# A two-layer decoder on one core: first loads issued a stage ahead, an output product in another bank, later sums, nine-block experts

### What does this kernel compute?

```python
# x: 32 x 112 x 256, ctx_1024: 32 x 375 x 256
# L0_attn: gated linear attention, 8 heads
q, k = elu(x @ Wq.T + bq), elu(x @ Wk.T + bk)
u, v = silu(x @ Wu.T + bu), silu(x @ Wv.T + bv)
out = ((q @ k.T) * causal) @ v
out = (u * rms_norm(out, scale)) @ Wo.T + bo
# L0_xattn: q, k, v from x and ctx (256 wide, 16 heads), softmax over the
#           queries (axis=1), then @ Wo + bo
# L0_ffn: causal attention, then a mixture of 8 experts, the best 2 of each row,
#         3584 rows x 2, at most cap = 1120 rows for each expert
exp_in = padded_tokens.reshape(8, 1120, 256)
act = gelu(einsum('ech,ehf->ecf', exp_in, moe_w1))      # f = 1024
exp_out = einsum('ecf,efh->ech', act, moe_w2)
moe = zeros.at[padded_ids].add(exp_out * padded_probs)
# L1_attn: gated recurrence with ternary weights
# L1_xattn: kv = ctx @ Wkv (1024 wide); k = softmax(k, axis=rows);
#           context = k^T v for each head: depends on ctx alone
# L1_ffn: int8 projection
x = x + each of the six, applied to layernorm(x)
```

### What was edited?

Five things. The weights and the first context rows of cross-attention are loaded in linear attention (`CrossLoads`). The side work's weights and its first context rows are loaded ahead of the stage that uses them: for `dispatch` in causal attention, for `combine` in `experts`, for the gated recurrence in `combine`. In linear attention the output product goes to `ps_t`, so the values no longer wait until the residual of the item before has been read out of `ps_v`. In `dispatch` the routing's product on TensorE comes behind the side work's key step, two steps later; in `combine` the sums of VectorE come behind the side work, two steps later, and `bn_aggr` is called with them. An expert's 1120 rows are nine blocks (eight of 128 and one of 96) in three units of three, where they were ten of 112 in five units of two; each hidden chunk has a bank of its own out of three, in place of two chunks to a bank out of four, and each output block has its own bank.

```diff
...
+            following.load(sp)
...
-                    last = nc.vector.scalar_tensor_tensor(x, ps_v[0:S, b * D:(b + 1) * D], rr[:, b:b + 1],
+                    last = nc.vector.scalar_tensor_tensor(x, ps_t[0:S, b * D:(b + 1) * D], rr[:, b:b + 1],
...
+                if later(k):
+                    pe.wait_ge(x2_done[p], k)
...
             def values(k, p):
                 pe.wait_ge(xnT_done, item(k, p) + 1)
-                if not (isinstance(k, int) and item(k, p) == 0):
-                    pe.wait_ge(x2_done[1 - p], k + p)
+                after(k, p, pe, vb_done)
...
+                pe.wait_ge(xnT_done, item(k, p) + 1)
                 for b in range(2):
                     for i in range(DC):
-                        last = nc.tensor.matmul(ps_v[0:S, b * D:(b + 1) * D], gT[:, i, b * S:(b + 1) * S],
+                        last = nc.tensor.matmul(ps_t[0:S, b * D:(b + 1) * D], gT[:, i, b * S:(b + 1) * S],
...
+class CrossLoads:
...
+    def rows(self, sp, b, p):
+        sp.dma_start(self.ct[:, p], self.ctx[b].rearrange("(c t) n -> t c n", c=TC)).then_inc(self.ready[p], 16)
+
+    def load(self, sp):
+
+        w, loaded = self.w, self.weights
+        for m in "qkvo":
+            sp.dma_start(self.wt[m][:], w["W" + m].rearrange("(c p) n -> p c n", p=P)).then_inc(loaded, 16)
+        for m in "qk":
+            sp.dma_start(self.bias[m][:], w["b" + m].rearrange("(c p) -> p c", p=P), allow_slow_non_contiguous=True).then_inc(loaded, 16)
+        sp.dma_start(self.bv[:], w["bv"].rearrange("(a n) -> a n", a=1).to_broadcast([TN, D])).then_inc(loaded, 16)
+        sp.dma_start(self.bo[:], w["bo"].rearrange("(a n) -> a n", a=1).to_broadcast([S, D])).then_inc(loaded, 16)
+        for p in range(2):
+            self.rows(sp, p, p)
...
-            for m in "qkvo":
-                sp.dma_start(wt[m][:], w["W" + m].rearrange("(c p) n -> p c n", p=P)).then_inc(weights, 16)
-            for m in "qk":
-                sp.dma_start(bias[m][:], w["b" + m].rearrange("(c p) -> p c", p=P),
-                             allow_slow_non_contiguous=True).then_inc(weights, 16)
-            sp.dma_start(bv[:], w["bv"].rearrange("(a n) -> a n", a=1).to_broadcast([TN, D])).then_inc(weights, 16)
-            sp.dma_start(bo[:], w["bo"].rearrange("(a n) -> a n", a=1).to_broadcast([S, D])).then_inc(weights, 16)
-
             def load(k, p):
                 if later(k):
                     sp.wait_ge(t_done, n(k, p) - 1)
-                sp.dma_start(ct[:, p], ctx[n(k, p)].rearrange("(c t) n -> t c n", c=TC)).then_inc(c_ready[p], 16)
+                    loads.rows(sp, n(k, p), p)
...
+            side.load(sp)
+            side.fetch_first(sp)
...
+    def fetch_first(self, eng):
+
+        for p in range(self.ring()):
+            self.fetch(eng)(0, p)
+
+    def fetch(self, eng, since=0):
         def fn(k, p):
+            if isinstance(k, int) and self.n(k, p) < since:
+                return
             self.after(k, p, eng, self.b_made if self.wide else self.t_made, 2, self.ring())
...
-def dispatch(nc, lg, rows, slots, gates, of_batch, xin, w, w1s, w2s, ternary, keys, count, c):
+def dispatch(nc, lg, rows, slots, gates, of_batch, xin, w, w1s, w2s, ternary, side, c):
...
-        side = Beside(keys, own, "di_ck_", True, 0, count, count)
+        side.open(own)
+        count = side.count
...
-            side.load(sp)
...
-            pipeline(pe, count, [(offsets, 0), (side.key(pe, 0, 1, 2, 3), 2), (side.gathered(pe), 3), (side.exps_t(pe, 0, 1, 2), 2),
+            pipeline(pe, count, [(side.key(pe, 0, 1, 2, 3), 2), (offsets, 2), (side.gathered(pe), 3), (side.exps_t(pe, 0, 1, 2), 2),
                                  (side.transposed(pe), 1), (side.weighted(pe), 3), (totals, 0)], count)
...
-                                  (side.copy_b(act), 3), (side.fetch(act), 0), (side.copy_e(act, 0, 1, 2), 2), (side.copy_t(act), 1), (side.put(act), 4)], count)
+                                  (side.copy_b(act), 3), (side.fetch(act, side.ring()), 0), (side.copy_e(act, 0, 1, 2), 2), (side.copy_t(act), 1),
+                                  (side.put(act), 4)], count)
...
-    R2 = 2 * S
-    PER = CAP // R2
+def experts(nc, xin, yout, w1, w2, w1s, w2s, ln_w, ln_b, side, c):
+
+
+
+    BL = 3
+    R = BL * P
+    PER = -(-CAP // R)
+    LAST = CAP - (PER * BL - 1) * P
     FC = F // P
+    HB = 3
     UN = NE * PER
...
-        xr = sb("xr", [S, 2, 2, D])
-        xT = sb("xT", [P, 2, DC, R2])
-        hT = sb("hT", [P, 2, FC, R2])
-        y = sb("y", [S, 2, 2, D])
-        ps_t = pb("t")
-        ps_h = [pb(f"h{i}") for i in range(4)]
-        ps_y = [pb(f"y{i}") for i in range(2)]
+        xr = sb("xr", [P, 2, BL, D])
+        xT = sb("xT", [P, 2, DC, R])
+        hT = sb("hT", [P, 2, FC, R])
+        y = sb("y", [P, 2, BL, D])
+        ps_t = [pb(f"t{i}") for i in range(DC)]
+        ps_h = [pb(f"h{i}") for i in range(HB)]
+        ps_y = [pb(f"y{i}") for i in range(BL)]
...
+        def rows_of(p, b):
+
+            return LAST if p % PER == PER - 1 and b == BL - 1 else P
+
+        def count(p):
+            return (BL - 1) * P + rows_of(p, BL - 1)
+
+        def at(a, k, p, b, blocks):
+
+            first = 2 * CAP * k + CAP * (p // PER) + R * (p % PER) + P * b
+            many = P if blocks > 1 else rows_of(p, b)
+            return a[bass.ds(first, blocks * many)].rearrange("(b s) n -> s b n", s=many)
...
+            def fetch_beside(k, p):
...
+                if p < side.ring() and not later(k):
+                    side.fetch(sp)(0, p)
...
-                    sp.wait_ge(m2_done, n(k, p) - PER)
+                    sp.wait_ge(m2_done, BL * (n(k, p) - PER))
...
-                sp.dma_start(xr[:, p % 2], rows(xin)[n(k, p)]).then_inc(x_ready[p % 2], 16)
+                sp.dma_start(xr[:, p % 2, 0:BL - 1], at(xin, k, p, 0, BL - 1)).then_inc(x_ready[p % 2], 16)
+                sp.dma_start(xr[0:rows_of(p, BL - 1), p % 2, BL - 1:BL], at(xin, k, p, BL - 1, 1)).then_inc(x_ready[p % 2], 16)
             def store(k, p):
-                sp.wait_ge(y_done, n(k, p) + 1)
-                sp.dma_start(rows(yout)[n(k, p)], y[:, p % 2]).then_inc(y_stored[p % 2], 16)
-
-            pipeline(sp, UN, [(store, 3), (load, 0)], U)
+                sp.wait_ge(y_done, BL * n(k, p) + BL - 1)
+                sp.dma_start(at(yout, k, p, 0, BL - 1), y[:, p % 2, 0:BL - 1]).then_inc(y_stored[p % 2], 16)
+                sp.wait_ge(y_done, BL * n(k, p) + BL)
+                sp.dma_start(at(yout, k, p, BL - 1, 1), y[0:rows_of(p, BL - 1), p % 2, BL - 1:BL]).then_inc(y_stored[p % 2], 16)
+
+            pipeline(sp, UN, [(store, 3), (load, 0), (fetch_beside, 2)], U)
             for s in y_stored:
-                sp.wait_ge(s, 16 * (UN // 2))
+                sp.wait_ge(s, 32 * (UN // 2))
...
         @block.tensor
         def _(pe):
             def transposed(k, p):
-                pe.wait_ge(x_ready[p % 2], 16 * (turn(k, p) + 1))
+                pe.wait_ge(x_ready[p % 2], 32 * (turn(k, p) + 1))
                 after(k, p, pe, xT_done)
                 for i in range(DC):
-                    for b in range(2):
-                        last = nc.tensor.transpose(ps_t[:, i * R2 + b * S:i * R2 + (b + 1) * S],
-                                                   xr[:, p % 2, b, i * P:(i + 1) * P], c["ident"][0:S, 0:S])
+                    for b in range(BL):
+                        r = rows_of(p, b)
+                        last = nc.tensor.transpose(ps_t[i][:, b * P:b * P + r], xr[0:r, p % 2, b, i * P:(i + 1) * P], c["ident"][0:r, 0:r])
                 last.then_inc(t_done, 1)
             def up(k, p):
                 pe.wait_ge(xT_done, n(k, p) + 1)
                 if p % PER == 0 and later(k):
                     pe.wait_ge(w_ready[p // PER], 32 * k)
-                for h in range(4):
-                    after(k, p, pe, g_done[h])
-                    for j in range(2):
-                        f = 2 * h + j
-                        for i in range(DC):
-                            last = nc.tensor.matmul(ps_h[h][:, j * R2:(j + 1) * R2], w1s[:, p // PER, i, f * P:(f + 1) * P],
-                                                    xT[:, p % 2, i], start=i == 0, stop=i == DC - 1)
-                    last.then_inc(h_done[h], 1)
+                for f in range(FC):
+                    if not (isinstance(k, int) and FC * n(k, p) + f < HB):
+                        pe.wait_ge(g_done, FC * n(k, p) + f - HB + 1)
+                    for i in range(DC):
+                        last = nc.tensor.matmul(ps_h[(FC * p + f) % HB][:, 0:count(p)], w1s[:, p // PER, i, f * P:(f + 1) * P],
+                                                xT[:, p % 2, i, 0:count(p)], start=i == 0, stop=i == DC - 1)
+                    last.then_inc(h_done, 1)
             def down(k, p):
-                after(k, p, pe, y_done, 2)
-                for b in range(2):
+                for b in range(BL):
+                    r = rows_of(p, b)
```

(119 more changed lines are left out.)

13 lines of the change are left out of this document (4 added, 9 removed).

### Where does the old version spend its time?

The page is one execution under the profiler, slowest core; times in us unless marked ns, Lnnn a source line. Parts: engine busy times, 40 slices in busy tenths (PEclk is TensorE's granted clock), DMA queues, the critical chain, the costliest instruction groups (busy, mean ns, idle before and its releaser), DMA issues. The chain is left out here.

```text
span 2898.8 us, 46615 instructions
## 1 busy us (share of the span) xinstructions
PE 2404.2 (83%) x15636; PEld 1764.5 (61%) x15636; DVE 1769.0 (61%) x4318; ACT 1326.8 (46%) x3308; POOL 836.8 (29%) x777
## 2 busy tenths in 40 slices
PE   4777699999995899698999999778687878647774
PEld 3555456666664677467898999645455555425553
DVE  6666688888885888540000000065689999957884
ACT  1222167777774445342222222133456666535663
POOL 1000056666663444430000000170111212114553
PEclk9999899999998999799999999889899999968996
DMA  3000010100102301611121211340100000010001
GB/s 75 1 0 0 25 35 28 33 29 29 33 24 84 128 32 40 175 68 35 61 68 61 67 61 61 77 132 24 28 22 15 22 15 14 6 36 19 19 16 51
DMA packets 135221, 126.87 MB, mean 44 GB/s; under 512 B 44720, under 2 KB 126455, under 8 KB 134184
## 3 DMA queue, kind: packets, MB, share of 16 engines
q1 hardware_dynamic: 120936, 104.02, 12.1%
q0 software_dynamic: 5760, 12.87, 1.5%
q10 hardware_dynamic: 8384, 8.24, 0.9%
HBM read 82.30 MB, written 40.95 MB: 43 GB/s over the span
## 5 line engine op out<-in xcount | busy, mean ns | idle before, releaser
L1949 DVE COPY ex_y<-ex_ps_y 112x512 f32<-112x512 f32 x40 | 27.7, 691 | 519.2 <-PE ex_ps_y L1916 519.2
L1916 PE MATMUL ex_ps_y<-moe_w,ex_hT 128*112 128x256 f32 x1280 | 282.9, 379 | 0.0
L1938 ACT ACTIVATE ex_hT<-ex_ps_h 128x448 f32<-128x448 f32 x160 | 86.9, 543 | 408.0 <-PE ex_ps_h L1906 408.0
L876 ACT ACTIVATE ca_es<-ca_scores,ca_nm 125x112 f32<-125x112 f32 x1024 | 257.3, 402 | 27.6 <-DVE ca_nm L735 27.5
L1906 PE MATMUL ex_ps_h<-ex_xT,moe_w 128*128 128x224 f32 x1280 | 251.0, 355 | 1.1 <-ACT ex_xT L1930 1.1
L1916 PEld LDWEIGHTS ex_ps_y<-moe_w,ex_hT 128*112 128x112 f32 x1280 | 223.7, 177 | 46.4
L1906 PEld LDWEIGHTS ex_ps_h<-ex_xT,moe_w 128*128 128x128 f32 x1280 | 244.0, 192 | 4.4 <-ACT ex_xT L1930 1.5
L1980 POOL DMA_INDIRECT co_rows<-expert_out,moe_batch_slots x64 | 63.8, 997 | 622.0 <-issue 622.0
L735 DVE TENSOR_REDUCE ca_nm<-ca_scores 125x8 f32<-125x896 f32 x192 | 198.9, 1075 | 45.5 <-PE ca_scores L824 45.5
L937 POOL TENSOR_TENSOR ca_folded<-ca_es 125x896 f32<-125x896 f32 x96 | 200.2, 2085 | 72.1 <-ACT ca_es L876 65.1
L824 PE MATMUL ca_scores<-ca_qm,ca_kT 64*125 64x448 f32 x768 | 179.8, 572 | 5.5 <-ACT ca_es L876 3.0
(11 more groups left out here) (472 smaller groups left out, 5795.7 us busy)
## 6 DMA issues: line engine op xcount, KB each, us to landing
moe_w<-L_ffn_moe_w SPq DMA_DIRECT2D x16, 1024.0 KB, 16.5
ca_ct<-ctx SPq DMA_DIRECT2D x32, 375.0 KB
expert_in<-ma_zeros SPq DMA_DIRECT2D x7, 1280.0 KB
ex_xr<-expert_in SPq DMA_DIRECT2D x40, 224.0 KB, 2.7
expert_out<-ex_y SPq DMA_DIRECT2D x40, 224.0 KB, 2.4
ck_ct<-ctx ACTq DMA_DIRECT2D x16, 375.0 KB
ck_ct<-ctx SPq DMA_DIRECT2D x16, 375.0 KB
lc_cx<-context_by_head SPq DMA_DIRECT2D x64, 64.0 KB
```

The source lines that it names most:

```text
L876: last = nc.scalar.activation(es[:, t, a * S:(a + 1) * S], ps_s[0:TN, 2 * i + h // 4, h % 4 * S:(h % 4 + 1) * S], ACT.Exp, bias=nm[:, t, a ...
L1916: last = nc.tensor.matmul(ps_y[p % 2][0:S, b * D:(b + 1) * D], hT[:, p % 2, f, b * S:(b + 1) * S], w2s[:, p // PER, f], start=f == 0, stop ...
L1938: nc.scalar.activation(hT[:, p % 2, 2 * h:2 * h + 2].rearrange("p f n -> p (f n)"), ps_h[h][:, 0:2 * R2], ACT.Gelu).then_inc(g_done[h], 1)
```

### How fast was the old version?

| stretch of the span, us | what is there | PE busy, us | DVE busy, us | POOL busy, us | granted PE clock | DMA share |
|---|---|---|---|---|---|---|
| 35 to 325 | linear attention | 225.19 | 197.40 | 19.12 | 0.92 | 0.00 |
| 340 to 380 | start of cross-attention | 20.10 | 29.75 | 3.20 | 0.69 | 0.22 |
| 1180 to 1200 | start of dispatch | 9.36 | 12.31 | 5.51 | 0.67 | 0.98 |
| 1200 to 1220 | dispatch | 16.16 | 12.93 | 15.43 | 0.69 | 0.76 |
| 1260 to 1800 | end of dispatch, experts | 528.74 | 47.57 | 4.15 | 0.99 | 0.19 |
| 1860 to 1880 | start of combine | 3.55 | 2.09 | 9.14 | 0.69 | 0.63 |
| 1880 to 1900 | combine | 7.96 | 12.38 | 15.43 | 0.67 | 0.77 |
| 1900 to 1920 | combine | 12.88 | 14.26 | 15.42 | 0.61 | 0.37 |
| 1940 to 1950 | combine | 10.00 | 7.15 | 7.74 | 1.00 | 0.48 |

### What was predicted before the run?

TensorE was taken to bound experts and most side work, VectorE linear attention's loop, transfers the stage starts. Linear attention 14, starts 56 and experts 32 us sum to 102 us, so 2904 becomes 2802 us; range 2775 to 2840 us.

### Did it help?

Run time went down by 3.6%.

The kernel after takes 2799.01 us, median of four runs (2797.98 to 2801.87), against 2905.12 us before in the same comparison: ratio 0.9636, 95% interval 0.9619 to 0.9653, 106.1 us less. The profiled execution took 2798.26 us with a span of 2796.5 us, 102.2 us less than the 2898.8 us before.

A forecast was written before the change was run, and what follows sets the result against it.

The forecast's parts named there:

- The forecast's opening claim: Whole kernel: TensorE bounds experts and most side work, VectorE the linear attention loop, transfers the stage starts.
- the 0.93 us: Linear attention: VectorE's wait for the values is what shortens the loop; times 16 items, 14 us off.
- some regained in clock: Whole kernel: some time expected back from the clock, beside some gain lost in longer fill and drain; no size given.
- 12 of TensorE's 15.0 us wait for context rows: Cross-attention start: the 15.0 us wait goes, VectorE's own work takes some back, 12 us off.
- 26 of the 34.4 us: Combine start: waits of 16.4 us for rows and 18.0 us for VectorE's side step; 26 us counted.
- the 64 gathers with a tail of sums: Combine: after both waits, 64 gathers of 997 ns with a tail of sums bind it, so 26 us counted.
- counts in full: Experts: hardly any idle TensorE time, so the 32 us saved in both products counts in full.
- a tenth of the second product: Experts: nine blocks for ten at the same 256 columns, so 282.9 us falls by a tenth, 28 us off.
- The feared wait for a Gelu in each of three banks: Experts, strongest way to slower: 192 waits of some 0.5 us, 96 us, toward 2927 us; slower had 2% chance.
- the feared 15 us for rows: Experts, strongest way to slower: longer units add 15 us of waits for rows, toward 2927 us; slower had 2% chance.
- Forecast 10 us: Dispatch start: loses its 11.5 us, with routing behind one key step, 10 us off.
- Forecast 8 us: Gated recurrence start: loses 17.0 us but keeps its own parameter loads, 8 us off.

### Why the sum came out right, and which of its terms did not

The forecast was 2802 us as a sum of 102 us saved; the kernel took 2799.0 us, 106.1 us less, and its profile shows 102.2 us less. The main causes of the outcome are three. The nine blocks in the experts gave 30.6 us when made alone. The output product in another bank gave 25.0 us alone. In combine, earlier loads and later sums took most of the 28.7 us that came off the stage (alone the loads gave 2.9 us there, the sums 13.8 and the nine blocks 3.2). All the first loads alone gave 12.9 us in the whole kernel, most of it in dispatch and cross-attention. That the total is so near is in part luck, since errors cancel: linear attention gave 16 us more than forecast, and cross-attention 9, dispatch, experts and recurrence 3 each less. The forecast's opening claim, that transfers bound the stage starts, was too simple: with the rows there in time, VectorE's chain held TensorE in cross-attention and in combine.

**Linear attention: the path was right, the clock was left out, and the term came to half the size.** The forecast said that the loop hangs on VectorE, and that of TensorE's wait of 1.83 us for the residual only the 0.93 us count that VectorE idles for the values, 14 us in all (fifteen intervals; its "times 16" would be 14.9). That step held: in a kernel without clock falls but with the old bank the loop took 279.6 us, with the new bank alone 263.8 us, 15.8 us over fifteen intervals. What the sum left out is the clock, although the profile before showed 0.92 for this stretch; the forecast spoke only of "some regained in clock", without a price or a place. Before the change the granted clock fell to 0.50 for 3.4 us nine times in the loop, and an item with a fall took up to 1.9 us more. After it no item had one. That these falls come from TensorE's idle time was tested on the kernel before: filling TensorE's wait for the residual by useless matmuls removed the falls right after that wait, but seven falls behind the transposes remained and the time stayed at 2904.0 us; filling its wait ahead of the transposes as well removed all, and took the loop from 292.6 to 279.6 us and the kernel to 2894.4 us. So of the 28.8 us that the bank takes off the loop, 13.0 us are clock and 15.8 us the shorter path. The clock's part varies with the execution: in three more kernels with this loop unchanged it fell 9, 9 and 13 times, and the loop took 291.2 to 297.5 us. In the change both idle times shrink: the wait for the residual is gone, and the one ahead of the transposes falls from 18.8 to 12.9 us in total. A new wait comes in, for the keys, 1.33 us in most items and up to 1.5 us, and brings on no fall. Falls did come behind a wait of 1.4 us ahead of the transposes, so the length of one wait alone does not decide; what of the idle time does is not shown.

The trace agrees here with the Trainium skill, page "TensorE: Matmul & The Clock Gate", section "A second HAM failure mode: psum-queue depth-cycling", which tells of a kernel whose TensorE idled briefly and often between groups of matmuls, so that its clock swung between half and full rate and it lost throughput by that. No single wait in the loop before, from 50 us on, was over 2.0 us.

**Cross-attention: the wrong wait was priced.** The forecast took 12 of TensorE's 15.0 us wait for context rows. But TensorE can't go on to the second sequence until VectorE has added the bias to the first one's values, and VectorE does that only behind the scaling of a bias and the statistics of the 28 sequences that are left. In the kernel before VectorE waited for the bias's transfer:

```profile
DVE ca_bq L713 <- DMA ca_bo<-L_xattn_bo: 4.5, 1, 4.5
```

This is about what came off. In the timeline of the kernel after, TensorE begins at 321.00 us, but VectorE is in the statistics from 325.47 us and adds the bias of the values at 339.70 us, and TensorE now waits 3.13 us for it, where it waited 0.20 us before:

```profile
325.40 0.16 DVE L735 TENSOR_SCALAR ca_bq<-ca_bq 128x2 f32<-128x2 f32 x1
325.47 9.24 DVE L143 BATCH_NORM_STATS2 rows_a_ln_st<-rows_a_x 112x6 f32<-112x256 f32 x28
...
339.70 0.68 DVE L748 TENSOR_TENSOR ca_vb<-ca_bank_b,ca_bv 125x512 f32<-125x512 f32 x1
340.30 0.41 DVE L750 TENSOR_TENSOR ca_vb<-ca_bank_c,ca_bv 125x256 f32<-125x256 f32 x1
...
340.86 0.51 PE L804 MATMUL ca_bank_a<-ident,ca_ct 125*128 125x125 f32 x3 [3.13 <-DVE ca_vb L750]
```

TensorE began this second sequence 28.0 us after its last instruction of linear attention before, and 23.2 us after it in the change. With the loads alone the stage gave 4.1 us, in the whole change 2.8 us.

**Combine: the two waits were right, the bound behind them was not.** The forecast counted two waits in series, 16.4 us for rows and 18.0 us for VectorE's side step behind sums whose gathered rows were still out, and took 26 of the 34.4 us; the stage gave 28.7 us. TensorE's idle time in it fell from 38.5 to 12.6 us, by 25.9 us, and its busy time by 2.8 us, with the clock at 0.50 for 6.8 us of the stage in place of 41.0. In the timeline of the kernel before the side step comes when the sums of twelve sequences are done, 36 us after the stage began:

```profile
1902.56 0.43 DVE L2011 BATCH_NORM_STATS2 rows_b_ln_st<-rows_b_x 112x6 f32<-112x256 f32 x1
1902.90 0.53 DVE L1635 TENSOR_REDUCE ck_most<-co_ck_bank 128x1 f32<-128x375 f32 x1
1903.47 0.21 DVE L1640 TENSOR_SCALAR ck_low<-ck_most,ck_nk_low 128x1 f32<-128x1 f32 x1
```

The loads are worth nothing there without the later sums: alone they left TensorE's idle time at 38.7 us, since it arrived sooner and then waited 30.6 in place of 18.0 us for the same side step, and the 2.9 us that the stage gave are in TensorE's busy time, at a clock that was low for 6.8 us less. The sums alone took 13.8 us, since the rows still came 17.7 us late. The nine blocks alone took 3.2 us off the same stage, so the pair has 8.8 us more than the parts. The pair was not run without the rest of the change. The whole change (106.1 us) has 17.0 us more than its four parts made alone (25.0 + 30.6 + 12.9 + 20.6 = 89.1 us); that half of this is the pair is likely, but the parts' times differ from their stages by up to 7 us (the sums alone gave 20.6 us and their stage 13.8, the bank 25.0 us and its stage 29.5). The forecast's bound, the 64 gathers with a tail of sums, did not set the end: the last gather was issued at 1879.5 us, and the sums, now taken in turns with the side work, ended at 1921.8 us beside TensorE's side work at 1923.2 us.

**Experts: right, but for "counts in full".** The forecast took a tenth of the second product, 28 us, and 4 us of the first, and said that both count in full. In part 5 of the profile's page the second product fell by 30.1 us and the first by 3.8 us, but TensorE's first to last instruction by 28.2 us. The groups' busy times overlap at their edges: with the transposes they add up to 556.3 us in a stretch of 538.2 us before, and to 523.3 us in 510.0 us after, with 24 units in place of 40. The feared wait for a Gelu in each of three banks did not come: TensorE waits 1.4 us in the first product, and that for its input rows. Nor did the feared 15 us for rows: TensorE waits 8.6 us for them, 9.4 us before.

**Dispatch: about right.** Forecast 10 us, measured 6.9 us in the whole change and 6.7 us with the loads alone. The 11.5 us for weights went, and 5.6 us came back in the wait for the side step (14.1 us for 8.5). With the loads alone TensorE waited 7.6 us for the routing's running sums and 5.0 us for the side step; with the later product too, 14.1 us for the side step and nothing for the routing. So the later place moved the wait, and the two stages, 135.5 and 135.3 us, leave it little. It was not tried by itself.

**Recurrence: not shown.** Forecast 8 us, and the stage took 4.6 us less. But across six kernels with its code and loads unchanged (the one before among them) it took 535.1 to 544.8 us, and with the loads moved alone 541.3 us. A gain of this size is inside that spread. TensorE's wait for rows there fell from 17.0 to 7.7 us and its wait for the first quantized rows grew from 5.2 to 12.6 us, so that little is left even of the 9.3 us.

### What carries over to other kernels?

Price an earlier load by the engine that is last to be ready at that start, not by TensorE's wait: here waits of 15.0 and 16.4 us for rows gave 4.1 and 2.9 us when only the loads were moved, because VectorE held a later step. Where two waits follow each other at a start, take both away together and judge the pair. And where a loop shows a granted clock below 1.00 between stretches at 1.00, a shorter idle time of TensorE can be worth nearly as much again as the path that it shortens (13.0 us beside 15.8 us here); look for every idle place in the item, since removing one may leave the falls to another.

### What did the runs show of the hardware?

The clock can be bought with useless work. Eight more matmul calls an item on an engine that VectorE's chain holds up made the kernel before 9.6 us faster (ratio 0.9959, 0.9943 to 0.9976), since the clock no longer fell in the loop. The four ahead of the values alone did nothing (ratio 1.0002). The busy time of TensorE between 50 and 290 us does not order these kernels: it is 190.8 us in the kernel before (nine falls in its loop; 191.4 to 192.6 us and nine to thirteen falls in three kernels with the same loop), 198.3 us with the bank alone (none), 208.0 us with the four calls ahead of the values (seven) and 221.7 us with all eight (none). The falls that were left with the four ahead of the values all came behind the wait ahead of the transposes, 1.4 us an item; with the bank alone that wait is at most 1.0 us and brings on none, nor does the wait for the keys there, 15 times and up to 1.5 us. How short an idle time has to be, and where, was not tried.
